# A gated cross-attention block on one core: context rows loaded a step ahead, and the order of two kinds of score matmuls

## The chip, the core and the metric

The kernel runs on one core of one Trainium2 chip. The metric is the device time of one launch in microseconds (us), the median of several runs. The core has five engines that run beside each other, each with its own queue worked off in order: PE (matrix multiply), DVE (vector), ACT (activation functions), POOL (general purpose) and SP, which here only issues transfers (DMAs). They wait for each other by semaphores.

## The reference, cut to what matters

x is 32 batches of 256 rows of 256 numbers, ctx the same shape. Two layers of cross-attention and feed-forward follow each other:

```python
x = x + tanh(g_xattn[0]) * L0_xattn(layernorm(x), ctx, ctx)   # stage A: 16 heads of queries, one shared head of keys and values
x = x + tanh(g_ffn[0])   * L0_ffn(layernorm(x))               # stage B
x = x + tanh(g_xattn[1]) * L1_xattn(layernorm(x), ctx)        # stage C
x = x + tanh(g_ffn[1])   * L1_ffn(layernorm(x))               # stages D (self-attention) and E (experts)

# L1_xattn:
qp = q @ Wq.T
idx = argmax(qp @ kv.T, -1)               # for each row the nearest context row
mem = kv[idx]
mk, mv = split(mem @ Wkv.T)               # 16 numbers each, shared by all heads
attn = softmax(heads(qp) @ mk.T / 4)
out = (attn @ mv) @ Wc.T
```

L0_xattn is the same without the choice of the nearest rows: keys and values come straight from ctx, with biases.

## The kernel before, in words

One function, mqa, builds stages A (kind "A") and C (kind "C", also called gathered). Each works through 32 batches as a software pipeline: a step i finishes batch i-1, computes the exps of batch i, the row maxima of batch i+1 and the preparation of batch i+2. What each engine does in a step, and in which order, is written out by hand as strings of items: PAIR_PE, PAIR_ACT, PAIR_DVE, PAIR_POOL for the engines, and PAIR_SP for the queue of transfers, which both stages share. A "-" behind an item means that it belongs to the batch before. Steps 2 to 27 are a hardware loop of two steps, the others are unrolled.

The items that matter here, for PE in stage C:

- p0 to p5 prepare batch i+2: p0 turns the normalized rows (line 848), p1 makes the queries (line 874), p2 multiplies queries and context (line 884; it waits for ctx_in, the landing of the context rows in CTX), p3 turns the one-hot rows of the nearest context row (line 888; DVE's item p2, nearest, makes them), p4 makes keys and values of all context rows (line 892, the last reader of CTX), p5 picks the chosen ones (lines 895 and 898). In stage A there are only p0, p1 and p2, and p2 (lines 877 and 880) is the reader of CTX.
- x0 to x7 are the score groups, made by the function both. A group holds two scores_t for ACT's exps (line 931, a_k or c_k_stationary, 512 columns each, one on row half 0 to 63 and one on 64 to 127 of PE) and two scores for DVE's row maxima (line 913, two matmuls of 256 columns each, again one on each half). Each of these is a generator; both takes one matmul from each in turn, in rounds. Three PSUM banks serve each kind, so a scores_t waits for an exp some groups back (exp_done), and a scores for a row maximum (sc_used).
- v0 and v1- multiply the exps with the values (line 956); T0, T1-, OT- and PR- finish a batch (lines 973, 848, 986); NM0 and NM1- turn the row maxima (line 993), ACT copies them (line 692), SP stores them and loads them again as rows (load0, load1-) under the stacked queries.

SP's items in a step: NM1- stores maxima of the second half (line 449), q3- loads the last quarter of the stacked queries (line 443), load1- loads the maxima back (line 463), ctx loads the context rows of batch i+2 (line 419), store writes out the split queries (lines 432 and 433; they come from POOL), q0, q1, q2 load quarters of them back, NM0 and load0 are the first half's maxima. ctx waits for kf_ready, which counts the batches whose keys ACT has copied (line 649 in C, 651 in A), as CTX has two buffers and batch b goes where b-2 was:

```python
if known(b, 2):
    sp.wait_ge(kf_ready, b - 1)
sp.dma_start(CTX[:, n, :, :], a["ctx_t"]...).then_inc(ctx_in[n], 16)
```

x4 is the first group that needs q3- (the scores of heads in the second half), x6 the first that needs load1-.

Of the kernel before, what the change touches and what calls it, by code (L numbers as in the profile page):

```python
# [27 lines left out]
def sl(i, n):  # L28
    return bass.ds(i, n)
# [18 lines left out]
    "A": "split bias ones stationary neg_max0 keys neg_max1",  # L48
    "C": "ones split stationary neg_max0 keys neg_max1",
}  # L50
PAIR_SP = "NM1- q3- load1- ctx store q0 NM0 q1 load0 q2"


MHA_PE = "x0 NM1- T0- x1 v1- x2 p3 T1- x3 p0 x4 p4 x5 p5 OT- x6 p1 NM0 x7 p2 v0 PR-"
# [4 lines left out]
class Kernel:  # L59
# [161 lines left out]
    def mqa(self, kind):  # L221
# [4 lines left out]
        with ExitStack() as c:  # L226
# [86 lines left out]
            def there(i, x):  # L313
                if not isinstance(i, int):
                    return True
                if x == "NM1-":
                    return 0 <= i < B
                if x[-1] == "-":
                    return 1 <= i <= B
                if x[0] == "x":  # L320
                    return -1 <= i < B
                if x[0] == "t" or x in ("v0", "T0"):
                    return 0 <= i < B
                if x[0] == "s" or x in ("NM0", "NM1"):
                    return -1 <= i < B - 1
                if x == "N":
                    return -3 <= i < B - 3
                return -2 <= i < B - 2
# [22 lines left out]
            def at(s, d):  # L351
                i, j, n = s
                return i + d, j + (n + d) // 2, (n + d) % 2
# [24 lines left out]
            def known(b, least):  # L378
                return not (isinstance(b, int) and b < least)
# [12 lines left out]
            def started(i):  # L392
                return i, i // 2, i % 2
# [6 lines left out]
            def _(sp):  # L400
# [14 lines left out]
                def ctx(s):  # L415
                    b, j, n = s
                    if known(b, 2):
                        sp.wait_ge(kf_ready, b - 1)
                    sp.dma_start(CTX[:, n, :, :], a["ctx_t"][sl(b, 1)].rearrange("o (c p) s -> p (o c) s", p=P)).then_inc(ctx_in[n], 16)

                def stored(i, k):

                    if isinstance(i, int) and i > B - 2:
                        return 64 * (B - 2) + 112 + 16 * k
                    if isinstance(i, int) and i == B - 2:
                        return 64 * i + 80 + 16 * (2 if k == 3 else k)
                    return 16 * (4 * i + (5, 6, 8, 9)[k])

                def store(s, done):
                    b, _, n = s  # L430
                    sp.wait_ge(qs_ready, 2 * b + 2)
                    sp.dma_start(self.q_rows[n][:, 0:2], QS[:, n].bitcast(F32)).then_inc(rows_out, 16)
                    sp.dma_start(self.q_rows[n][:, 2], QS[:, n, 0].bitcast(F32)).then_inc(rows_out, 16)
                    sp.wait_ge(rows_out, done)

                def stack(s, quarter):
                    b, j, n = s
                    m, pair = quarter // 2, quarter % 2
                    if known(b, 2):
                        sp.wait_ge(st_ready, 4 * (8 * (j - 1) + (4 * n + quarter + 1)))  # L440
                    heads = self.q_rows[n].rearrange("(e h d) k m s -> e m (d k) h s", e=2, h=4)
                    for e in range(2):
                        sp.dma_start(QST[64 * e:64 * e + 3 * DK, n, 4 * m + 2 * pair:4 * m + 2 * pair + 2].bitcast(F32),
                                     heads[e, m, :, 2 * pair:2 * pair + 2]).then_inc(q_in[m], 16)

                def max_store(s, x):
                    m = int(x[2])
                    freed(sp, s, x)
                    sp.dma_start(self.nm_rows[m], NMT[:, m]).then_inc(rows_out, 16)

                def max_load(s, m, done):
                    b, j, n = s
                    if known(b, 1):
                        sp.wait_ge(nm_in, 64 * (b - 1) + (32 * m + 64))
                    elif m:
                        sp.wait_ge(nm_in, 32)
                    if known(b, 2):
                        sp.wait_ge(st_ready, 8 * (4 * (j - 1) + (2 * n + m + 1)))
                    sp.wait_ge(rows_out, done)
                    rows = self.nm_rows[m].rearrange("(e k h) s -> e k h s", e=2, k=2)  # L460
                    for e in range(2):
                        first = 64 * e + 3 * DK
                        sp.dma_start(QST[first:first + 2, n, 4 * m:4 * m + 4].bitcast(F32), rows[e]).then_inc(nm_in, 16)

                def item(x, s):
                    i = s[0]
                    if x == "ctx" and there(i, "p0"):
                        ctx(at(s, 2))
                    elif x == "store" and there(i, "p0"):
                        store(at(s, 2), stored(i, 2))  # L470
                    elif x in ("q0", "q1", "q2") and there(i, "p0"):
                        stack(at(s, 2), int(x[1]))
                    elif x == "q3-" and there(i, "NM0"):
                        stack(at(s, 1), 3)
                    elif x in ("NM0", "NM1-") and there(i, x):
                        max_store(s, x)
                    elif x == "load1-" and there(i, "NM1-"):
                        max_load(s, 1, stored(i, 1))
                    elif x == "load0" and there(i, "NM0"):
                        max_load(at(s, 1), 0, stored(i, 3))  # L480

                def prologue():
                    for b in range(2):
                        ctx(started(b))
                    store(started(0), 32)
                    for quarter in range(4):
                        stack(started(0), quarter)
                    store(started(1), 64)
                    for quarter in range(3):
                        stack(started(1), quarter)  # L490
                    item("NM0", started(-1))
                    max_load(started(0), 0, 80)

                def step(s):
                    for x in PAIR_SP.split():
                        item(x, s)

                steps(sp.Fori, prologue, step, lambda s: None)

            @block.gpsimd  # L500
# [333 lines left out]
            def _(pe):  # L834
# [84 lines left out]
                def scores_t(s, u):  # L919
                    b, j, n = s  # L920
                    m, pair, c, e = u // 8, u // 4 % 2, u // 2 % 2, u % 2
                    if u == 0:
                        pe.wait_ge(kb_ready, b + 1)
                    if u % 8 == 0:
                        pe.wait_ge(nm_in, 64 * b + (32 * m + 32))
                    done = 16 * b + before(n, u)
                    if known(b, 1) or u > 2:
                        pe.wait_ge(exp_done, done)
                    rows = slice(64 * e, 64 * e + 3 * DK + 2)
                    first = 4 * m + 2 * pair  # L930
                    mm(st_bank[bank(n, u)], KB[rows, n, c * P:(c + 1) * P], QST[rows, n, first:first + 2].rearrange("p h q -> p (h q)"),  # L931
                       start=True, stop=True, skip_group_check=True).then_inc(st_ready, 1)
                    yield

                def both(s, g):
                    turned, plain = [], []
                    for u in (2 * g, 2 * g + 1):
                        if u < 4 and there(s[0], f"t{u + 12}-"):
                            turned.append(scores_t(at(s, -1), u + 12))
                        if u >= 4 and there(s[0], f"t{u - 4}"):  # L940
                            turned.append(scores_t(s, u - 4))
                        if there(s[0], f"s{u}"):
                            plain.append(scores(s, u))
                    for runs in (turned, plain, plain):
                        for run in runs:
                            next(run, None)

# [11 lines left out]
                def item(x, s):  # L959
                    if not there(s[0], x):  # L960
                        return
                    if x[0] == "x":
                        both(s, int(x[1:]))
                    elif x[0] == "v":
                        values(s, x)
# [42 lines left out]
                def tail(s):  # L1008
                    for g in range(2):
                        both(s, g)  # L1010
                    for x in ("v1-", "T1-", "OT-", "PR-"):
                        item(x, s)
# [1604 lines left out]
```

## Time and profile before

| | |
|---|---|
| median of 3 runs | 4248.5 us (4246.8 to 4254.8) |
| the profiled execution's own time | 4250.5 us |
| its span in the trace | 4248.7 us |
| PE busy | 3703.6 us, 87% |
| DVE busy | 2328.5 us, 55% |
| ACT busy | 1912.4 us, 45% |
| POOL busy | 940.1 us, 22% |
| mean granted PE clock | 0.93 of 2.4 GHz |

The stages follow one another: A runs up to about 650 us, B to about 1095, C to about 2080, then D and E. In the lists, busy is the time in which an engine had an instruction under way, "idle before" the time in which it had none ahead of that group of instructions, and the releaser is what ended that idle time. In a timeline, neighbouring instructions of one kind are merged into a row with their count.

### The profile page before, as it was taken

To read this page: it belongs to the slowest core of one execution; us is meant where nothing else is said; L and a number is where in the kernel's file an instruction comes from. 1 tells how busy PE (TensorE), PEld (TensorE's weight loads), DVE (VectorE), ACT (ScalarE), POOL (GpSimd) and SP (SyncE) were. 2 spreads that over 40 slices of the span, in tenths; PEclk is the share of its full clock that TensorE was granted. 3 is DMA by queue.
4 is the path that set the end of the run, shared out by engine and by line. 5 is a ranking of instruction groups with operands and counts; after the bars stand their busy time and mean duration, and the time that the engine had idled before them with its cause. 6 is when DMAs were issued, how large, how long until landed. Compare 5 with 4: busy or idle time off the path is not lost. (4 is left out here: it accounts for less than half of the span.)

```text
span 4248.7 us, 78893 instructions
## 1 busy us (share of the span) xinstructions
PE 3703.6 (87%) x24660; PEld 2656.0 (63%) x24682; DVE 2328.5 (55%) x5371; ACT 1912.4 (45%) x3548; POOL 940.1 (22%) x2422
## 2 busy tenths in 40 slices
PE   5999994666677777787789999999899999999999
PEld 3666662444454545454446666666688888888888
DVE  5777775999455545555446666665433333333333
ACT  2666664888243434344445555555322222222231
POOL 2334430000121212121145555555100000000000
PEclk8999997888688888888889999999899999999999
DMA  4333330000111211111100000000200000000000
GB/s 151 101 104 105 105 95 27 1 0 0 54 59 58 67 58 65 60 63 62 44 1 23 22 20 20 20 20 26 87 30 16 15 30 15 27 18 15 30 15 16
DMA packets 160501, 185.12 MB, mean 44 GB/s; under 512 B 17936, under 2 KB 140816, under 8 KB 160400
## 3 DMA queue, kind: packets, MB, share of 16 engines
q1 hardware_dynamic: 160400, 183.82, 13.4%
q8 instruction: 58, 0.95, 0.1%
q14 instruction: 43, 0.35, 0.0%
HBM read 106.16 MB, written 77.59 MB: 43 GB/s over the span
## 5 line engine op out<-in xcount | busy, mean ns | idle before, releaser
L664 ACT ACTIVATE c_exps<-psum 128x512 f32<-128x512 f32 x512 | 282.2, 596 | 380.3 <-PE psum L931 380.1
L765 DVE TENSOR_REDUCE a_neg_max<-psum 128x2 f32<-128x512 f32 x512 | 328.1, 686 | 116.9 <-PE psum L913 112.2
L765 DVE TENSOR_REDUCE c_neg_max<-psum 128x2 f32<-128x512 f32 x512 | 333.1, 686 | 88.7 <-PE psum L913 87.6
L1452 DVE TENSOR_REDUCE d_neg_max<-psum 128x2 f32<-128x256 f32 (+1 forms) x512 | 261.1, 552 | 202.5 <-PE psum L1591 200.4
L1353 ACT ACTIVATE d_exps<-psum 128x512 f32<-128x512 f32 (+1 forms) x512 | 223.4, 488 | 224.0 <-PE psum L1618 222.5
L2543 PE MATMUL psum<-e_hidden_l,e_e_l_high 128*128 128x512 f32 x1024 | 321.0, 395 | 2.7 <-issue 2.7
L884 PE MATMUL psum<-c_ctx,c_q 128*128 128x256 f32 x256 | 116.0, 632 | 202.1 <-DMA c_ctx<-in_ctx_t_dram 200.6
L664 ACT ACTIVATE a_exps<-psum 128x512 f32<-128x512 f32 x512 | 278.2, 594 | 6.2 <-PE psum L931 6.2
L2484 DVE SCALAR_TENSOR_TENSOR e_y<-psum,wts,e_y 128x192 f32<-128x192 f32 x256 | 107.0, 418 | 246.6 <-PE psum L2562 246.6
L526 POOL TENSOR_TENSOR c_pool_dump<-c_pool_hold 128x1 f32<-128x1 f32 x288 | 56.3, 195 | 783.3 <-PE psum L956 481.5
L2543 PEld LDWEIGHTS psum<-e_hidden_l,e_e_l_high 128*128 128x128 f32 x1024 | 192.8, 188 | 48.1 <-issue 3.1
L884 PEld LDWEIGHTS psum<-c_ctx,c_q 128*128 128x128 f32 x256 | 78.4, 321 | 227.6 <-issue 185.8
L1591 PE MATMUL psum<-d_k_by_parity,d_q_high_low 32*128 32x256 f32 (+1 forms) x1536 | 207.8, 374 | 0.0
L1615 PE MATMUL psum<-d_q_by_parity,d_k_stationary 32*128 32x512 f32 (+1 forms) x1536 | 205.8, 371 | 0.0
L2449 DVE CAST e_hidden_l<-e_hidden_f 128x512 fp32r<-128x512 f32 x160 | 72.0, 450 | 238.0 <-ACT e_hidden_f L2347 238.0
L2543 PE MATMUL psum<-e_hidden_l,e_e_l_low 128*128 128x512 f32 x512 | 202.0, 394 | 0.0
L2347 ACT ACTIVATE e_hidden_f<-psum 128x512 f32<-128x512 f32 x160 | 94.3, 599 | 224.4 <-PE psum L2543 220.8
L743 DVE COPY c_hold<-psum 128x1 f32<-128x1 f32 x32 | 5.1, 158 | 300.3 <-PE psum L884 300.3
L2562 PE MATMUL psum<-e_out_weights,e_hidden_e_up 128*128 128x192 f32 x1024 | 169.1, 326 | 0.0
L2562 PEld LDWEIGHTS psum<-e_out_weights,e_hidden_e_up 128*128 128x128 f32 x1024 | 166.1, 190 | 0.0
L2543 PE MATMUL psum<-e_xt,e_e_w_high 128*128 128x512 f32 x512 | 160.5, 394 | 0.0
L956 PE MATMUL psum<-c_exps,c_v_ones 128*32 128x512 f32 x1024 | 149.7, 709 | 3.7 <-issue 3.7
(382 smaller groups left out, 9037.3 us busy)
## 6 DMA issues: line engine op xcount, KB each, us to landing
a_q_stacked<-q_high_low SPq DMA_DIRECT2D x256, 96.0 KB, 2.2
c_q_stacked<-q_high_low SPq DMA_DIRECT2D x256, 96.0 KB, 2.2
q_high_low<-a_q_high_low SPq DMA_DIRECT2D x32, 512.0 KB, 2.7
q_high_low<-c_q_high_low SPq DMA_DIRECT2D x32, 512.0 KB, 2.7
x_all<-in_x_dram SPq DMA_DIRECT2D x4, 2048.0 KB, 15.9
a_ctx<-in_ctx_t_dram SPq DMA_DIRECT2D x32, 256.0 KB, 2.8
q_high_low<-a_q_high_low SPq DMA_DIRECT2D x32, 256.0 KB, 2.9
c_ctx<-in_ctx_t_dram SPq DMA_DIRECT2D x32, 256.0 KB, 2.7
```

The lines of the kernel that those rows point to most:

```text
L664: s_.activation(EX[:, exp_slot(t)], st_bank[bank(n, t)], ACT.Exp).then_inc(exp_done, 1)
L765: v.tensor_reduce(NM[:, m, :, e, h], sc_bank[bank(n, u)].rearrange("p (t k) -> p t k", t=2), AX.X, ALU.max, negate=True).then_inc(sc_used, 1)
L884: i = mm(w[:, t * S:(t + 1) * S], QF[:, n, cc, t * P:(t + 1) * P], CTX[:, n, cc], start=cc == 0, stop=cc == DC - 1)
L956: i = mm(w_bank[f][32 * r:32 * r + 32, :], VP[:, n, k, :], EX[:, 8 * half + 4 * k + r, :], start=k == 0, stop=k == 1)
L1353: s_.activation(EX[:, 4 * m + r, cols], st_bank[bank(n, t)][:, 0:256 if k else 512], ACT.Exp).then_inc(exp_done, 1)
L1452: v.tensor_reduce(NM[:, :, t, r, m], sc_bank[bank(n, u)][:, 0:512 if t else 256].rearrange("p (e k) -> p e k", e=2), AX.X, ALU.max, negate ...
L1591: i = mm(out, QS[rows, n, x, m, t * P:(t + 1) * P], KE[rows, y, m, :, 0:keys], start=False, stop=k == 2, skip_group_check=True)
L1615: mm(out, KT[rows, x, m, c * P:(c + 1) * P], QE[rows, y, m, :, first:S], start=False, stop=False, skip_group_check=True)
L2347: s_.activation(TMP[:, TMP_SLOT[n][k]], ring[at % RING], ACT.Gelu).then_inc(blk_used, 1)
L2484: v.scalar_tensor_tensor(Y[:, t, M0:D], ob[m % 2], self.WTS[:, sl(4 * g + t, 1), e], Y[:, t, M0:D], ALU.mult, ALU.add).then_inc(o_used, 1)
L2543: i = mm(ring[at % RING], WT[name][x][:, cc, b * P:(b + 1) * P], rhs, start=cc == 0 and k == 0, stop=cc == chunks[name] - 1 and k == 2)
L2562: i = mm(ob[m % 2], PLAIN[src][:, cc, t * P:(t + 1) * P], WO[name][:, cc], start=cc == 0, stop=cc == 3)
```

## The change

Three edits, all in mqa, so for stages A and C:

1. In SP's step the item ctx moves from behind load1- to the very front, and it now loads the rows of batch i+3 instead of i+2. The condition that there is such a batch is now that of the item N (i below 29), so as many batches are loaded as before.
2. In the prologue of SP the context rows of batch 2 are loaded behind the first store.
3. In a score group the order of the rounds is short, short, long instead of long, short, short.

```diff
-PAIR_SP = "NM1- q3- load1- ctx store q0 NM0 q1 load0 q2"
+PAIR_SP = "ctx NM1- q3- load1- store q0 NM0 q1 load0 q2"
...
                     i = s[0]
-                    if x == "ctx" and there(i, "p0"):
-                        ctx(at(s, 2))
+                    if x == "ctx" and there(i, "N"):
+                        ctx(at(s, 3))
                     elif x == "store" and there(i, "p0"):
                         store(at(s, 2), stored(i, 2))
...
                     for b in range(2):
                         ctx(started(b))
                     store(started(0), 32)
+                    ctx(started(2))
                     for quarter in range(4):
                         stack(started(0), quarter)
...
                         if there(s[0], f"s{u}"):
                             plain.append(scores(s, u))
-                    for runs in (turned, plain, plain):
+                    for runs in (plain, plain, turned):
                         for run in runs:
                             next(run, None)
```

## Rows read from the trace of the kernel before

**Rows 1.** The page's costliest groups: busy, mean ns | idle before, releaser.

```profile
L884 PE MATMUL psum<-c_ctx,c_q 128*128 128x256 f32 x256 | 116.0, 632 | 202.1 <-DMA c_ctx<-in_ctx_t_dram 200.6
```

**Rows 2.** List of waits: who <- for whom, us in total, times, longest.

```profile
PE psum L884 <- DMA c_ctx<-in_ctx_t_dram: 200.6, 30, 6.9
```

**Rows 3.** Stretches: length, busy by engine, PEclk, DMA share, GB/s; A, C, a step of C.

```profile
200.00:600.00 400.00, 388.93 (x2796) 248.91 (x2796) 300.32 (x611) 263.64 (x545) 163.69 (x457) 1.00 0.32 104
1200.00:1930.00 730.00, 561.66 (x3510) 364.97 (x3512) 387.93 (x924) 297.21 (x618) 148.35 (x472) 0.84 0.19 62
...
1502.00:1519.40 17.40, 17.15 (x124) 12.05 (x122) 12.85 (x27) 11.17 (x23) 6.21 (x20) 1.00 0.23 81
1519.40:1526.00 6.60, 0.00 (x0) 0.00 (x0) 1.00 (x2) 1.40 (x4) 0.00 (x0) 0.63 0.29 75
1526.00:1531.90 5.90, 5.83 (x24) 3.04 (x24) 1.96 (x9) 0.00 (x0) 0.00 (x0) 0.54 0.00 0
```

**Rows 4.** Timeline of PE, a step of C: start, us, line, count [idle before].

```profile
1495.41 3.75 PE L884 MATMUL psum<-c_ctx,c_q 128*128 128x256 f32 x8 [6.68 <-DMA c_ctx<-in_ctx_t_dram]
...
1499.10 2.69 PE L956 MATMUL psum<-c_exps,c_v_ones 128*32 128x512 f32 x16
1501.71 0.50 PE L931 MATMUL psum<-c_q_stacked,c_k_stationary 50*128 50x512 f32 x2
...
1504.15 0.39 PE L931 MATMUL psum<-c_q_stacked,c_k_stationary 50*128 50x512 f32 x1
1504.75 0.50 PE L931 MATMUL psum<-c_q_stacked,c_k_stationary 50*128 50x512 f32 x1 [0.22 <-ACT c_exps L664]
...
1508.81 1.92 PE L956 MATMUL psum<-c_exps,c_v_ones 128*32 128x512 f32 x16
...
1519.00 0.39 PE L993 MATMUL psum<-ident_f,c_neg_max_parts 128*16 128x128 f32 x2
1526.07 3.75 PE L884 MATMUL psum<-c_ctx,c_q 128*128 128x256 f32 x8 [6.69 <-DMA c_ctx<-in_ctx_t_dram]
```

**Rows 5.** Timeline of SP's issues in the same step.

```profile
1514.45 0.79 SPq L443 DMA_DIRECT2D c_q_stacked<-q_high_low  x2
1520.82 0.31 SPq L449 DMA_DIRECT2D neg_max_rows<-c_neg_max_t  x1
1521.28 0.80 SPq L443 DMA_DIRECT2D c_q_stacked<-q_high_low  x2
...
1523.21 0.41 SPq L419 DMA_DIRECT2D c_ctx<-in_ctx_t_dram  x1
```

**Rows 6.** The page's DMA issues: count, KB each, median us to landing.

```profile
c_q_stacked<-q_high_low SPq DMA_DIRECT2D x256, 96.0 KB, 2.2
...
c_ctx<-in_ctx_t_dram SPq DMA_DIRECT2D x32, 256.0 KB, 2.7
```

**Rows 7.** Timeline of ACT in the same step.

```profile
1509.00 0.38 ACT L649 ACTIVATE c_k<-psum 128x256 f32<-128x256 f32 x1 [0.98 <-PE psum L898]
...
1518.52 0.60 ACT L641 ACTIVATE c_q<-psum 128x512 f32<-128x512 f32 x1 [1.68 <-PE psum L874]
...
1520.44 0.36 ACT L692 ACTIVATE c_neg_max_t<-psum 16x256 f32<-16x256 f32 x1
```

**Rows 8.** Timeline of PE at the start of stage C.

```profile
1108.48 1.97 PE L884 MATMUL psum<-c_ctx,c_q 128*128 128x256 f32 x8 [0.73 <-issue]
```

**Rows 9.** Timeline of PE in A: a score group; then line 913's durations.

```profile
409.85 0.50 PE L931 MATMUL psum<-a_q_stacked,a_k_stationary 50*128 50x512 f32 x2
410.19 0.40 PE L913 MATMUL psum<-a_k_moving,a_q_stacked 48*128 48x256 f32 x4
410.52 1.92 PE L956 MATMUL psum<-a_exps,a_v_ones 128*32 128x512 f32 x16
...
L913 PE MATMUL psum<-a_k_moving,a_q_stacked x36: 272/278/340, 300.1 to 318.5; 48*128 48x256 f32 x36
```

**Rows 10.** Waits of A, 200 to 600 us.

```profile
PE psum L993 <- POOL a_neg_max_parts L588: 8.8, 22, 0.5
```

## The prediction

> **What bounds the kernel now.** First the page's list of costly groups, sorted for idle time rather than busy time. The matrix engine (PE) stands idle for 202.1 us ahead of line 884, the product of queries and context in stage C, and nearly all of it is put down to one thing: the transfer that fills c_ctx [rows 1]. The list of waits says the same as 200.6 us in 30 waits, so 6.69 us each, one for every step that prepares a batch [rows 2]. ACT and DVE are idle longer still, but their releaser is PE, so they only pass the wait on.
>
> Next the table of stretches, for what kind of time this is. Stage A (200 to 600 us) is full: PE busy 388.9 of 400 us at clock 1.00. Stage C (1200 to 1930) is not: 561.7 of 730 at 0.84. One step of C cut in three shows why: 17.4 us of full work at clock 1.00, then 6.6 us with no matmul, then 5.9 us of work at 0.54, near the lower level of 1.2 GHz [rows 3]. The gap thus costs twice: the wait, and the slow matmuls behind it.
>
> Then the PE timeline of that step: the last transpose before the gap starts at 1519.00 (0.39 us long), p2 (line 884) at 1526.07 [rows 4]. SP's timeline gives the reason: in SP's step the context load stands behind NM1-, q3- and load1-. NM1- is issued at 1520.82, when ACT's copy of the maxima is there, and ctx only at 1523.21 [rows 5]. It lands a median 2.7 us later [rows 6]; 1523.21 + 2.7 = 1525.9, and p2 starts at 1526.07. In A, p2 stands late in PE's order, and a stage whose PE is 97% busy has no such gap: the move is worth 0 there.
>
> **Part 1: the load moved, and one step earlier.** SP's last issue of a step (q2) is at 1514.45 and NM1- of the next at 1520.82; ctx at the front falls into that hole, behind nothing. Its issue holds SP for 0.41 us [rows 5], inside a hole of 5.6 us (1514.45 + 0.79 to 1520.82), so it costs SP nothing. It is now for batch i+3 and its wait asks that the keys of batch i+1 be copied (kf_ready). They are copied by ACT in the step before, at 1509.00 [rows 7], 6 us before SP gets there, so this wait never holds NM1- queued behind it. The data have a whole step to land. In the prologue, ctx of batch 2 waits for the first keys and so do the stacks behind it; but the first row scores come after both batches' preparation on PE, so I take 0, at most some us once in each stage. What ctx leaves behind also helps: store, q0 and q1 no longer follow it. The step issues the same DMAs.
>
> What is late next for p2? It needs the p1 copy on ACT, 1518.52 + 0.60 = 1519.12 [rows 7], and PE's own NM1- transposes, at 1519.00 plus 0.31 of spacing. So p2 starts at about 1519.3 and 6.69 us are gone. Behind it: v1- needs the last exps and the copy of the maxima, done on ACT at 1520.80 (1520.44 + 0.36) [rows 7]; p2 ends at 1521.2, so no wait, with 0.4 us to spare. x4 needs q3-: issued 1521.28 to 1522.08, the second of its two at 1521.7, plus 2.2 us landing [rows 6] = 1523.9; PE reaches x4 after p2 (1.9), v1- (1.9) and 1504.15 - 1501.71 = 2.4 us of x2, p4 and x3 [rows 4], at 1525.5. Slack 1.6 us. The stall in x4 (its second long matmul starts at 1504.75, not with the first at 1504.15 [rows 4]) remains: exps and row maxima there follow v1- and p2 by the same distances.
>
> The clock: the first p2 of the stage, at full clock, took 1.97 us for its 8 matmuls [rows 8], where each after a gap takes 3.75 [rows 4]: 1.78. The v1- behind it takes 2.69 against 1.92 for the v0 of the same step with the same 16 matmuls [rows 4]: 0.77. Without the gap C is like A, where the clock is 1.00 over 400 us [rows 3], so I count both back. Sum for a step: 6.69 + 1.78 + 0.77 = 9.24; times 30 = **277 us**. The step now takes 30.66 us (p2 at 1495.41, the next at 1526.07 [rows 4]) and should take 21.4.
>
> A rule that speaks against the second half of that sum stands in the Trainium skill, "TensorE: Matmul & The Clock Gate", section "Part 4: PE-mode transpose": transposes don't count as activity for the clock in the way other matmuls do. Stage C has 24 of them in a step (p0, p3, T0, T1-, OT- four each, NM0 and NM1- two each). By that rule C could stay slow between its bursts; the trace disagrees for A, with 20 a step, all but p3's, and the clock at 1.00. What it would leave is a rival below.
>
> **Part 2: the order in a score group.** A group was: two long matmuls (line 931, 512 columns, one on each half of the rows), then two rounds of two short ones (line 913, 256 columns). Now the two short rounds come first. Same instructions; a step has 8 groups, both stages 512 in all. In A [rows 9]: the long pair starts at 409.85, short round one at 410.19 (0.34), round two 0.12 later (0.40 for four, less 0.278 for one), the next item at 410.52 (0.21). Sum 0.67. The trace has no group in the new order. Bounds: the 0.21 exceeds the 0.12 by 0.09, which is what changing to the next item's shape costs behind a short round. If a long pair hides that, a group is 0.09 shorter; if the long pair's own loads now come to light behind a short round as well, it is 0.09 longer. Times 512: 46 us either way. I take 0, since round two, whose loads also ran behind a short round, was at 0.12, close to its stream.
>
> Waits: the row maxima get their scores 0.34 us sooner, the exps 0.34 later. In A this touches one exposed wait: NM1- on PE waits 0.41 us for the parts of the maxima from POOL (8.8 us in 22 steps) [rows 10]; POOL waits for DVE's last row maximum, and that for PE's short rounds of x7. Sooner by 0.34, but the next group then meets DVE's first maximum, so I take 0.25 x 30 = **7 us** (bounds 0 and 10). ACT in A is busy 264 of 400 us [rows 3], and between groups stands other work almost everywhere, so exps 0.34 later cost 0 there. In C x3 and x4 are neighbours: t5 waits for an exp (0.22) [rows 4], which comes 0.34 later, while the short rounds, which waited for DVE, come sooner. 0, bounds plus and minus 0.3 x 30 = 9 us.
>
> **Sum.** Profiled run 4250.5 - 277 - 7 = 3966.5; it lies 2.0 above the median of the runs shown (4248.5), so the forecast is **3964**.
>
> **The rivals.**
> - *The clock is not given back.* The gap goes but p2 and v1- stay at 1.2 GHz, or other items take their place in being slow: 2.55 x 30 = 77 us less gain, 4041. For: C has small stalls (x4, T0). Against: 17.4 us of C at 1.00 with the same stalls. 0.06.
> - *A new wait in the place of the old.* q3- or the copies behind NM1- come late for x4 and v1-, as everything behind them is now 9 us nearer. It decides when SP's NM1- slips by over 1.6 us; a slip of 3 us leaves 1.4 x 30 = 42, and up to half of the old wait 100: 4006 to 4064. 0.09.
> - *The new order starves ACT.* PE stands at the short rounds for DVE while ACT lacks its long pair, so each group shows the long pair's 0.34 us: 512 x 0.34 = 174, giving 4138. For: PE takes its instructions in order. Against: in A only one group of eight shows a wait on DVE. 0.02.
> - *Slower than before.* Place: the score groups. The two row halves no longer run beside each other and loads are not hidden, because a short round is too short for that. Six matmuls one after another last 2 x 0.497 (the second timeline of rows 9: 0.50) + 4 x 0.278 = 2.1 us against 0.67: 1.44 x 512 = 737, giving 4701. It decides from 0.54 us a group (277 / 512), group over 1.21. Against: the pairs stay neighbours in the queue, and short rounds at 0.12 already run side by side. 0.02.
> - *It does nothing:* the transfer is not what p2 waits for; then the time stays within 10 us of 4248. Landing and start agree to 0.2 us, so 0.01.
>
> **How the numbers follow.** Forecast 0.80, rivals 0.06, 0.09, 0.02, 0.02, 0.01. The forecast's own bounds are 46 (groups) and 9 (waits) each way and 7 of the A term, 3909 to 4026; both ends at once need each of 512 groups at its extreme, so I draw them in a little, to 3925 and 4020 (its lower part of the second rival lies inside). Faster by over 0.2% (8.5 us, about what a measurement of this kernel can tell from no change): 0.97, within 0.01, slower 0.02.
>
> **What would show it.** Right: no wait of line 884 on c_ctx; p2 in about 1.97 us and v1- in 1.92; clock of C about 1.00; the step of C near 21.4 us; all of stage C some 280 us shorter; stages A, B, D and E as before within 15 us. SP's ctx issue directly behind q2. Wrong: a new releaser ahead of p2, v1- or x4 (the copy of p1, q_stacked); line 884 still at 634 ns a matmul; a score group over 0.76 us; a longer stage A.

## The result, and the profile after

The changed kernel takes 3985.1 us (median of four runs, 3975 to 3992) where the kernel before takes 4248.8: ratio 0.9375, 95% interval 0.9354 to 0.9397, 264 us less. The profiled execution took 3975.4 us with a span of 3973.6, so it was the shortest of the four; 4250.5 - 3975.4 = 275 us is what the two traces can explain. Forecast were 3964 and a gain of 284.

The page of the changed kernel, its list of costly groups (busy, mean ns | idle before, releaser); all line numbers behind 482 are one higher than before. The row of line 884 [rows 1] has dropped out of it. The row of ACT's exps, before and now:

```profile
L664 ACT ACTIVATE c_exps<-psum 128x512 f32<-128x512 f32 x512 | 282.2, 596 | 380.3 <-PE psum L931 380.1
...
L665 ACT ACTIVATE c_exps<-psum 128x512 f32<-128x512 f32 x512 | 285.5, 598 | 115.7 <-PE psum L932 113.1
```

The full list of groups, PE's rows of it, has line 885, as it is now, farther down, with neither the wait nor the slow matmuls (396 ns where it was 632):

```profile
L885 PE MATMUL psum<-c_ctx,c_q 128*128 128x256 f32 x256 | 64.6, 396 | 1.5 <-issue 1.5
```

The stretches (busy of PE, its loads, DVE, ACT, POOL, then clock), to be held against [rows 3]: 200 to 600 us lies in stage A, 1200 to 1700 in C.

```profile
200.00:600.00 400.00, 393.95 (x2782) 239.74 (x2780) 296.87 (x609) 270.41 (x546) 165.57 (x460) 1.00 0.32 104
...
1200.00:1700.00 500.00, 489.21 (x3458) 316.14 (x3460) 379.13 (x908) 296.35 (x609) 152.27 (x469) 1.00 0.28 90
```

Stage C has become as full as A: PE 98% busy instead of 77%, at clock 1.00 instead of 0.84. The timeline of PE shows one step of C from p2 to p3, to be held against [rows 4]:

```profile
1516.09 0.39 PE L994 MATMUL psum<-ident_f,c_neg_max_parts 128*16 128x128 f32 x2
1516.35 1.97 PE L885 MATMUL psum<-c_ctx,c_q 128*128 128x256 f32 x8
1518.24 1.92 PE L957 MATMUL psum<-c_exps,c_v_ones 128*32 128x512 f32 x16
...
1522.52 0.27 PE L914 MATMUL psum<-c_k_moving,c_q_stacked 48*128 48x256 f32 x1
1523.23 0.50 PE L914 MATMUL psum<-c_k_moving,c_q_stacked 48*128 48x256 f32 x3 [0.44 <-DVE c_neg_max L766]
...
1523.90 0.40 PE L889 MATMUL psum<-ident_b,c_onehot 128*128 128x128 bf16 x4
```

p2 follows the transposes after 0.26 us and takes 1.97, v1- takes 1.92. The step is 21.46 us long (p3 at 1502.44, the next at 1523.90). The stall in x4 is still there; its short rounds now wait 0.44 us for DVE.

Where the 275 us lie: from the first weight load of stage C to the first matmul of D the kernel before needs 2131.4 - 1094.5 = 1036.9 us, the changed one 1856.9 - 1090.0 = 766.9, so 270. The other 5 lie ahead of C. In A the last matmul of PR- starts 4.3 us sooner (674.8 before, 670.5 now), but the first PR- is 4.6 us sooner already (106.6, 102.0): the steps of A are not shorter. That earlier start is scatter and not part of the gain: in a second trace of the changed kernel (timed again below) the first PR- is at 107.4.

### The profile page after: what moved, and what is told of

Its sections match the earlier page's. It is cut to its first block and busy times, and to the rows that moved or that the text cites. A ratio compares the mean times of both kernels' runs of the same rounds, so it can differ in the third digit from the quotient of the medians.

```text
span 3973.6 us, 78917 instructions
## 1 busy us (share of the span) xinstructions
PE 3630.5 (91%) x24682; PEld 2588.1 (65%) x24682; DVE 2322.7 (58%) x5371; ACT 1925.8 (48%) x3548; POOL 945.4 (24%) x2422
## 5 line engine op out<-in xcount | busy, mean ns | idle before, releaser
L914 PE MATMUL psum<-c_k_moving,c_q_stacked 48*128 48x256 f32 x1024 | 144.7, 338 | 19.8 <-DVE c_neg_max L766 17.9
L914 PEld LDWEIGHTS psum<-c_k_moving,c_q_stacked 48*128 48x128 f32 x1024 | 86.9, 189 | 116.1 <-DVE c_neg_max L766 66.0
L914 PEld LDWEIGHTS psum<-a_k_moving,a_q_stacked 48*128 48x128 f32 x1024 | 89.1, 188 | 100.0 <-issue 54.1
L914 PE MATMUL psum<-a_k_moving,a_q_stacked 48*128 48x256 f32 x1024 | 146.3, 340 | 6.2 <-DVE a_neg_max L766 3.0
```

What stands on the lines that cost most here:

```text
L914: i = mm(sc_bank[bank(n, u)][:, t * S:(t + 1) * S], QST[rows, n, 4 * m + h, t * P:(t + 1) * P], KA[rows, n], start=True, stop=True, skip_g ...
```

## The experiments

The theory: the gain is the gap ahead of p2 plus the slow clock behind it, it comes from the place of the load in SP's step, and the order of the rounds adds nothing to it.

**The two parts singly.** Part 1 alone is the changed kernel with the old order of rounds:

```diff
-                    for runs in (plain, plain, turned):
+                    for runs in (turned, plain, plain):
```

> Part 1 alone: context rows a step ahead and first, score groups in the old order (long, short, short). Theory (the gain is the gap in stage C and the slow clock behind it): the whole gain, 3975 to 3992, as the changed kernel. Rival (the order of the rounds carries part of it): over 4000. Second rival (the new order costs a little in stage A, whose steps went from 18.35 to 18.41 us): 3980 or a little less than the changed kernel.

Measured: 3973.5 us (3968 to 3985), ratio 0.9355 (0.9332 to 0.9378). The whole gain, and more than with both parts; 1.5 us below the expected range. Part 2 alone is the kernel before with that line as in the changed kernel:

> Part 2 alone: new order of the rounds, context load where it was. Theory: within 8 us of the kernel before (4241 to 4257), the wait of line 884 on c_ctx stays near 200 us. Rival (the order carries part of the gain): under 4235. Rival (order starves ACT): above 4260.

Measured: 4262.5 us over ten runs (4247 to 4270) against 4250.4 over thirteen, ratio 1.0028 (1.0014 to 1.0041). A miss: the order of the rounds costs 12 us. The wait on c_ctx stays at 200.4 us, so it has no hand in the gain. The total lies where the expectation put its rival "order starves ACT", above 4260, though far from the 174 us that this rival was priced at; what the order really does is taken up below.

**Place or time.** The next two change only the place of ctx in the kernel before, still for batch i+2:

```diff
-PAIR_SP = "NM1- q3- load1- ctx store q0 NM0 q1 load0 q2"
+PAIR_SP = "ctx NM1- q3- load1- store q0 NM0 q1 load0 q2"
```

> Against the kernel before only the place changes: ctx is first in SP's step but still loads batch i+2, no extra load in the prologue, old order of rounds. Theory (what counts is that the load no longer stands behind SP's wait for ACT's maxima): issued at the end of the step before, 4 us ahead of p2, it lands in time; same as part 1 alone, 3975 to 3992. Rival (the data need the whole step ahead): a gap stays ahead of line 884, over 4020.

Measured: 3969.2 us (3965 to 3973), ratio 0.9341 (0.9325 to 0.9356), some us better than expected. The place in front is enough; the whole step ahead, with its extra load in the prologue, brings nothing more.

```diff
+PAIR_SP = "NM1- ctx q3- load1- store q0 NM0 q1 load0 q2"
```

> Against the kernel before ctx moves only to the place behind NM1-, ahead of q3- and load1-, still for batch i+2, old order of rounds. Its issue falls from 1523.2 to about 1521.3 in the step of the profile before, so the gap shrinks from 6.7 to about 4.8 us. Theory without any change of the clock's part: 1.9 x 30 = 57 us less, 4192. If a shorter gap also gives back clock (2.5 us a step at most): down to 4115.

Measured: 4204.2 us, 46 less than before and 12 above the 4192 expected. The list of waits gives nearly the whole of it:

```profile
PE psum L884 <- DMA c_ctx<-in_ctx_t_dram: 155.5, 30, 5.6
```

200.6 - 155.5 = 45 us: the wait shrank by 1.5 us a step, not 1.9. Where p2 still starts behind 5.4 us of idleness, it takes as long as ever, though v1- behind it is fast already in some steps (the timeline of PE in one of them):

```profile
1505.30 3.72 PE L884 MATMUL psum<-c_ctx,c_q 128*128 128x256 f32 x8 [5.37 <-DMA c_ctx<-in_ctx_t_dram]
1508.95 1.92 PE L956 MATMUL psum<-c_exps,c_v_ones 128*32 128x512 f32 x16
```

**The clock's part by itself.** The load stays late, but PE has something to do meanwhile:

```diff
                     elif k == 2:
-                        pe.wait_ge(ctx_in[n], 16 * (j + 1))
                         if gathered:
                             freed(pe, s, "p1")
+                            fill = use(s, x)
+                            for r in range(12 if known(b, 2) else 0):
+                                mm(w_bank[fill][:, 0:S], Wq[:, 0, 0:P], XNT[:, 0], start=True, stop=True)
+                        pe.wait_ge(ctx_in[n], 16 * (j + 1))
```

> The kernel before with PE's gap filled: ahead of the wait for the context rows, each p2 of stage C from batch 2 on first does 12 needless products (24 matmuls of 256 columns, 5.8 us, whose result is overwritten). The load is as late as before. Theory (half a step's extra is the slow clock that follows an idle PE): p2 falls back to about 1.97 us and v1- to 1.92, so 2.55 x 30 = 77 us less than before, 4172 (4160 to 4195), clock in stage C near 1.00. Rival (the clock there is low for another reason, or the two items are slow since their data come late): 4249 or more.

Measured: 4174.7 us (4165 to 4180), ratio 0.983: 73 less than the 4247.9 of before beside it, for a kernel that does 360 products more. The timeline of PE in a step of C:

```profile
1519.57 5.42 PE L863 MATMUL psum<-c_xnt,c_wq 128*128 128x256 f32 x24
1526.42 1.99 PE L887 MATMUL psum<-c_ctx,c_q 128*128 128x256 f32 x8 [1.44 <-DMA c_ctx<-in_ctx_t_dram]
1528.35 1.92 PE L959 MATMUL psum<-c_exps,c_v_ones 128*32 128x512 f32 x16
```

The wait ends as late as before (the fill begins where p2 could, and p2 starts 6.85 us behind it), yet p2 and v1- are fast, and the clock over 1200 to 1900 us is 1.00, where it was 0.84. So a PE that idles for 6.7 us here pays 2.5 us more for what comes next, and these matmuls in the gap save that. The Trainium skill, "TensorE: Matmul & The Clock Gate", section "Why this matters for your kernels", warns of idle gaps between bursts of matmuls for this reason; the run agrees, 73 us for 30 gaps.

**Where the order costs.** The new order in stage C alone, then in A alone (each with part 1):

```diff
-                    for runs in (plain, plain, turned):
+                    for runs in ((plain, plain, turned) if gathered else (turned, plain, plain)):
```

> The changed kernel, but stage A keeps the old order of rounds (long, short, short); only C has the new one. Theory (the 12 us that the new order costs lie mostly in C, where its steps went from 21.30 to 21.46 us): 3978 to 3987. Rival (they lie in A): 3970 to 3976.

Measured: 3988.5 us (3986 to 3991), as the changed kernel, 1.5 us above the expected range.

```diff
-                    for runs in (plain, plain, turned):
+                    for runs in ((turned, plain, plain) if gathered else (plain, plain, turned)):
```

> Part 1 with the new order of rounds in stage A alone, the old order in C. If the cost of the new order lies in A: 3980 to 3988, as the changed kernel. If it lies in C, as the steps' lengths in the traces say (A longer by 1 to 2 us in all, C by 5 to 8): 3974 to 3978.

Measured: 3971.0 us (3969 to 3977), 3 us below the range expected if the cost lies in C. Beside it, on the same chip, the changed kernel and part 1 alone again:

> The changed kernel itself, timed again beside the three that follow on the same chip, since its first four runs spread over 16 us (3975 to 3992). If both parts act as seen singly: 3973 + 12 = 3985 (3978 to 3990).

Measured: 3988.1 us (3984 to 3993), ratio 0.9383 (0.9371 to 0.9396).

> Part 1 alone again, on the same chip as the changed kernel: 3973 (3969 to 3978) if the new order of rounds costs 12 us, 3985 if the difference seen so far was between chips.

Measured: 3975.9 us (3971 to 3977), ratio 0.9354 (0.9341 to 0.9366). So the difference is real, 12 us again, and with A alone in the new order it is gone: the cost lies in C.

> ctx first in SP's step, but for batch i+2 as before, again: 3969 to 3975, equal to part 1 alone within 5 us, if a step ahead brings nothing over the place in front.

Measured: 3968.7 us (3963 to 3980), ratio 0.9335 (0.9322 to 0.9348): not slower than part 1 alone, perhaps some us faster, the intervals just meet.

**Filling x4's stall.** Stall and T1- looked like a pair: T1- needs nothing that x4 waits for. First in the changed kernel, then with the old order of rounds:

```diff
-    "C": "p0 x0 p1 x1 NM1- p2 v1- x2 p4 x3 x4 p3 T1- x5 p5 v0 x6 NM0 OT- x7 T0 PR-",
+    "C": "p0 x0 p1 x1 NM1- p2 v1- x2 p4 x3 T1- x4 p3 x5 p5 v0 x6 NM0 OT- x7 T0 PR-",
```

> The changed kernel with T1- ahead of x4 in PE's order of stage C. x4 stands 0.6 us for DVE's row maxima and ACT's exp in each step; T1- (0.58 us) needs neither. If that stall is now on the path: 0.55 x 30 = 16 us less than the changed kernel, about 3968. If DVE's chain sets the pace there: no change, 3985.

Measured: 3986.7 us, the same as the changed kernel.

> A version to beat both: part 1 of the change, the old order of rounds, and T1- ahead of x4 in stage C. From part 1 alone (3973) less 0.54 x 30 = 16: 3957. If the stall moves on to x4's neighbours: 3965 to 3973.

Measured: 3982.1 us, 6 to 9 more than the two runs of part 1 alone. The timeline of PE shows why:

```profile
1511.01 0.66 PE L974 MATMUL psum<-ident_f,c_o_raw 128*128 128x128 f32 x4
1511.60 0.50 PE L932 MATMUL psum<-c_q_stacked,c_k_stationary 50*128 50x512 f32 x2
...
1512.32 0.40 PE L889 MATMUL psum<-ident_b,c_onehot 128*128 128x128 bf16 x4
1512.65 0.66 PE L932 MATMUL psum<-c_q_stacked,c_k_stationary 50*128 50x512 f32 x2
...
1513.98 1.10 PE L896 MATMUL psum<-c_onehot_t,c_kvp 128*128 128x256 f32 x4 [0.28 <-DVE c_o L780]
```

x4 is now 0.72 long without a stall, but x5 to p5 grew to 1.33 (0.66 before), as p5 needs the bank that DVE's half of T1- (c_o) still reads, behind DVE's row maxima. In this step DVE's chain sets the pace up to p5; taking PE's stall away only shows it later. The step is 21.53 us instead of 21.30.

## Why the prediction was right, and where it was not

**The gap and its clock.** Right, and shown part by part. Part 1 alone gives 4250.4 - 3973.5 = 277 us, and 4248.9 - 3975.9 = 273 the second time, where 277 was summed. The clock's share, 77 forecast, is 73 by the filled gap. p2 at 1.97, v1- at 1.92, a step of 21.30 (part 1 alone; 21.4 forecast). What was named as late next was not late: the list of waits of the changed kernel has none of line 885 on a transfer, and of q_stacked only small ones (1.8 us in all for C's line 914).

**The issue in front costs SP nothing.** Right. That the load ran a step ahead was counted as harmless; it was also needless, since the place in front is worth all of it.

**Transposes and the clock.** The rule of the Trainium skill ("TensorE: Matmul & The Clock Gate", "Part 4: PE-mode transpose") by which 24 transposes a step could hold the clock down gave a rival at 4041. The trace does not bear it out here: 1.00 from 1200 to 1700 us, the transposes among the rest.

**Stage A's 7 us.** Wrong. The step of the prediction that failed is "so I take 0.25 x 30 = 7 us". The wait of NM1- did shrink as said, from 8.8 us in 22 steps [rows 10] to

```profile
PE psum L994 <- POOL a_neg_max_parts L589: 2.2, 11, 0.3
```

but the time came back in two places. The group behind it meets DVE's first row maximum (0.98 us from its start to p1, against 0.75 before), as was half foreseen, and PR- now waits for ACT's copy of OT:

```profile
403.29 0.82 PE L914 MATMUL psum<-a_k_moving,a_q_stacked 48*128 48x256 f32 x4
...
404.27 1.99 PE L875 MATMUL psum<-a_xnt,a_wq 128*128 128x256 f32 x8
...
414.08 0.58 PE L914 MATMUL psum<-a_k_moving,a_q_stacked 48*128 48x256 f32 x4
414.42 0.53 PE L932 MATMUL psum<-a_q_stacked,a_k_stationary 50*128 50x512 f32 x2
414.88 1.99 PE L987 MATMUL psum<-a_wo,a_o_t 128*128 128x256 f32 x8
```

```profile
PEld psum L987 <- ACT a_o_t L686: 4.7, 19, 0.3
```

The last row is from the list of waits, 200 to 600 us; the kernel before has no such wait there. It is 0.80 us from x6 to PR- where an undisturbed group takes 0.67. Steps of A are 18.41 us against 18.35: nothing gained, some 2 us lost over the stage. So the prediction's "exps 0.34 later cost 0 there" did not hold in A either: what came late was a copy behind the exps. The run with the new order in A alone shows no more than scatter: 3971.0 against 3975.9, less than the spread of either.

**The order's term in C.** The prediction has "0, bounds plus and minus 0.3 x 30 = 9 us". That is wrong, and it is the larger part of the 21 us between forecast and time: part 2 alone costs 12 us, and so does the new order on top of part 1. The sum looked only at x4, and x3 and x4 together are 1.96 us long in both orders (1520.30 to 1522.26 in part 1 alone, 1521.94 to 1523.90 in the changed kernel). A group itself is not longer either: an undisturbed one in the new order takes 0.67 us in A (406.19 to 406.86), exactly the old figure, so the 46 us of bounds either way were not needed. The cost stands in two other places of the step, about half in each.

The first was left out: ACT's queue holds more than exps. The copies that other items of PE wait for stand behind them in order, and come later with them. The timelines of PE (OT-, T0, PR-) and of ACT (the copy of OT): part 1 alone, then the changed kernel:

```profile
1507.00 0.63 PE L849 MATMUL psum<-ident_f,c_o 128*128 128x128 f32 x4
1508.23 0.66 PE L974 MATMUL psum<-ident_f,c_o_raw 128*128 128x128 f32 x4
1508.75 1.97 PE L987 MATMUL psum<-c_wo,c_o_t 128*128 128x256 f32 x8
...
1508.04 0.57 ACT L686 ACTIVATE c_o_t<-psum 128x512 f32<-128x512 f32 x1
```

```profile
1508.57 0.62 PE L849 MATMUL psum<-ident_f,c_o 128*128 128x128 f32 x4
1509.80 0.66 PE L974 MATMUL psum<-ident_f,c_o_raw 128*128 128x128 f32 x4
1510.40 1.97 PE L987 MATMUL psum<-c_wo,c_o_t 128*128 128x256 f32 x8
...
1509.69 0.57 ACT L686 ACTIVATE c_o_t<-psum 128x512 f32<-128x512 f32 x1
```

From the start of OT- the copy comes 1.04 us later in the old order and 1.12 in the new, and PR- follows T0 after 0.52 and 0.60. The list of waits of the changed kernel, 1200 to 1700 us, has the wait for this copy, and that of part 1 alone has none:

```profile
PEld psum L987 <- ACT c_o_t L686: 3.7, 22, 0.2
```

The second place is p3 and T1-, between x4 and x5. Again part 1 alone, then the changed kernel:

```profile
1522.26 0.40 PE L889 MATMUL psum<-ident_b,c_onehot 128*128 128x128 bf16 x4
1522.49 0.61 PE L974 MATMUL psum<-ident_f,c_o_raw 128*128 128x128 f32 x4
1523.03 0.50 PE L932 MATMUL psum<-c_q_stacked,c_k_stationary 50*128 50x512 f32 x2
```

```profile
1523.90 0.40 PE L889 MATMUL psum<-ident_b,c_onehot 128*128 128x128 bf16 x4
1524.16 0.66 PE L974 MATMUL psum<-ident_f,c_o_raw 128*128 128x128 f32 x4
1524.74 0.50 PE L914 MATMUL psum<-c_k_moving,c_q_stacked 48*128 48x256 f32 x4
```

From p3 to x5 it is 0.77 us against 0.84. No late copy explains this: ACT had finished T1-'s copy at 1521.96 (1521.37 + 0.59), over 2 us before T1-. What is different is the neighbour, a long pair ahead of p3 where there was a short round, and a short round behind T1- where there was a long pair; why that costs 0.07 us stays open.

Stage C cut at its PR- items, three traces of each order (all with part 1; old: part 1 alone twice and order in A alone; new: changed kernel twice and order in C alone):

| us | old order | new order | difference of means |
|---|---|---|---|
| first load to first PR- | 97.4, 97.9, 98.3 | 98.8, 98.8, 102.8 | 2.3 |
| next 27 steps | 574.9, 574.8, 574.9 | 578.9, 578.6, 578.7 | 3.9 |
| to the last PR- | 67.9, 72.1, 67.1 | 70.4, 77.0, 68.9 | 3.1 |

The steps are shown: 0.14 us each, in every trace. The rest is less sure: in the first and the last row one trace of the new order carries most of the difference. In the last steps there is no p2, and PE waits for ACT and DVE again and again (1.43 us ahead of 1799.70 in the first trace below). Its clock falls there for longer in some executions than in others; that these waits bring it down is likely, not shown. Stretches of the last steps, the changed kernel again (77.0) and order in A alone (67.1):

```profile
1800.00:1820.00 20.00, 18.02 (x92) 8.25 (x89) 9.71 (x20) 9.17 (x19) 1.62 (x8) 0.57 0.05 14
1820.00:1840.00 20.00, 16.68 (x71) 6.39 (x70) 3.44 (x11) 9.87 (x21) 0.69 (x4) 0.74 0.01 4
```

```profile
1790.00:1809.00 19.00, 16.86 (x111) 9.18 (x109) 13.24 (x26) 11.01 (x23) 2.32 (x12) 0.91 0.12 37
1809.00:1826.00 17.00, 13.69 (x70) 5.79 (x69) 3.78 (x11) 9.49 (x20) 0.69 (x4) 0.90 0.02 4
```

The last row of the table differs by 8 us between traces of the same order in C, so this can explain part of the spread of 16 us in the first four runs. Whether the new order makes the low clock there more frequent, three traces can't settle; it stays open.

**The range** of 3925 to 4020 held, with some luck. The forecast missed by 21 us: 19 from the order of the rounds (+12 measured, -7 forecast); the other 2 are within the scatter of the runs. Those 19 are more than the bounds of the two terms that failed allow together (9 for C, 7 for A); they fit in because of the 46 us for longer groups, which never came.

The best version seen is neither of the two kernels but the one-line move of ctx to the front of SP's step with the old order of rounds, 3969 us in both series.

## What to carry to other kernels

Look for the load that stands in the queue behind a wait that has nothing to do with it: moved ahead of that wait it is worth the idle time and the slow clock behind it as well, here 200 and 73 us, and a place in front can be worth as much as a step ahead. An order that gives one engine its work sooner gives it to another later; count all that stands behind that work in the second engine's queue, copies included, before calling the delay free (here the copies were half of the cost in each step, and the other half is unexplained). And a stall of the full engine may only be the visible end of another's chain: filling it moved it on by one item.

## What was not expected of the hardware

Needless matmuls made the kernel faster: 5.4 us of them in each gap saved 73 us, with nothing else changed. And the low clock isn't found only behind gaps of several us: in the last steps of C, where the longest wait seen ahead of it was 1.43 us, the clock was 0.57 over 20 us in one execution, with PE shown as 90% busy, and 0.91 over 19 us of about the same steps in another, whose order of rounds in C was the old one. (That busy share is high partly because the matmuls themselves are slow.)
